# An attention pipeline on five engines: later places for rotary sums, query splits, U splits and the output product

## The diff under test

No operation is added or removed. With n the step:

- GpSimd: `rope_sum` of query n+3 instead of n+4 in step n; it and `tap_sum` stand ahead of the front end's work, and `normalise` behind it.
- ScalarE: `q_split` of query n+2 instead of n+3; `us_split` of a group stands behind the exponentials of its step, not at its start.
- VectorE: `us_rest` of a group goes from late in step 2m+5 to the start of step 2m+6; `q_rest` of query n+1 at the start of step n, instead of n+2 late in it; `z_norm` and `residual` stand later.
- TensorE: `output` of group m goes from step 2m+5 to step 2m+7.
- The DMA queue: the inverses go out before the swap of a step.

```diff
@@ TensorE, step @@
-                if n % 2 == 1 and 0 <= (n - 5) // 2 < GROUPS - 2:
-                    output((n - 5) // 2)
+                if n % 2 == 1 and 0 <= (n - 7) // 2 < GROUPS - 3:
+                    output((n - 7) // 2)
...
                 if n == LAST:
+                    output(GROUPS - 3)
                     turn_mx(Step(0, 0), 0)
@@ ScalarE, step @@
-                if n % 2 == 1 and 0 <= (n - 5) // 2 < GROUPS - 2:
-                    us_split((n - 5) // 2)
-                if n + 3 < LAST:
-                    q_split(n + 3)
+                if n + 2 < LAST:
+                    q_split(n + 2)
...
                 if n % 2 == 1 and s < TAPS and n < LAST:
                     tap_products(t, s)
+                if n % 2 == 1 and 0 <= (n - 5) // 2 < GROUPS - 2:
+                    us_split((n - 5) // 2)
@@ VectorE, step @@
-                if s == 4 and b >= 1:
-                    residual(b - 1)
+                if n % 2 == 0 and 0 <= (n - 6) // 2 < GROUPS - 2:
+                    us_rest((n - 6) // 2)
+                if n + 1 < LAST:
+                    q_rest(n + 1)
...
-                if s == 0 and 1 <= b < NB - 1:
-                    z_norm(t, 1, 1)
...
-                if s == 7 and more:
-                    z_norm(t, 2, 0)
...
-                if n % 2 == 1 and 0 <= (n - 5) // 2 < GROUPS - 2:
-                    us_rest((n - 5) // 2)
-                if 2 <= n + 2 < LAST:
-                    q_rest(n + 2)
...
+                if s == 0 and 1 <= b < NB - 1:
+                    z_norm(t, 1, 1)
+                if s == 7 and more:
+                    z_norm(t, 2, 0)
+                if s == 6 and 1 <= b:
+                    residual(b - 1)
@@ GpSimd, step @@
                 if n == 0:
                     x_rsqrt(t, 1)
+                if 2 <= s <= TAPS and n < LAST:
+                    tap_sum(t, s - 1)
+                if n + 3 < LAST:
+                    rope_sum(t, s + 3)
...
-                if 2 <= s <= TAPS and n < LAST:
-                    tap_sum(t, s - 1)
-                if n % 2 == 0 and 0 <= (n - 4) // 2 < GROUPS - 1:
-                    normalise((n - 4) // 2)
-                if n + LEAD < LAST:
-                    rope_sum(t, s + LEAD)
...
+                if n % 2 == 0 and 0 <= (n - 4) // 2 < GROUPS - 1:
+                    normalise((n - 4) // 2)
@@ DMA queue @@
+                if n % 2 == 1 and 0 <= (n - 3) // 2 < GROUPS:
+                    inverses_out((n - 3) // 2)
                 if n + LEAD < LAST:
                     swap(n + LEAD)
-                if n % 2 == 1 and 0 <= (n - 3) // 2 < GROUPS:
-                    inverses_out((n - 3) // 2)
```

More of the change, by code:

```diff
@@ L785, in _ @@
                 q_nope(t0, q, (Q, U, ST0, ST1)[q])
-            for n in range(3):
+            for n in range(2):
                 q_split(n)
@@ L1117, in _ @@
                 maxima(0, i)
-            q_rest(1)
             dve.wait_ge(x1_loaded, 16)
@@ L1265, in _ @@
             values_weights(0)
-            for q in range(LEAD):
+            for q in range(3):
                 rope_sum(t0, q)
```

## What the kernel has to compute

```python
q_latent = _layernorm(hidden_states @ q_a_w.T, q_a_ln_w, q_a_ln_b)
q_nope = (q_latent @ q_b_w.T).reshape(B, S, N_HEADS, D_NOPE)
q_rope = (q_latent @ q_rope_w.T).reshape(B, S, N_HEADS, D_ROPE)
...
q = jnp.concatenate([q_nope, q_rope], axis=-1)
k = jnp.concatenate([k_nope, jnp.broadcast_to(k_rope, (B, S, N_HEADS, D_ROPE))], axis=-1)
scores = jnp.einsum('bqhd,bkhd->bhqk', q, k) * scale
probs = jax.nn.softmax(scores, axis=-1)
attn = jnp.einsum('bhqk,bkhd->bqhd', probs, v)
attn = attn.reshape(B, S, N_HEADS * D_V)
return attn @ o_w.T
```

## Where the time went without the edit

| | |
|---|---|
| median of 3 runs | 848.28 us (847.81 to 852.87) |
| the profiled execution | 856.43 us, its span 854.6 us |
| TensorE busy | 762.8 us (89%) |
| VectorE busy | 504.3 us (59%) |
| ScalarE busy | 384.3 us (45%) |
| GpSimd busy | 276.3 us (32%) |
| mean granted TensorE clock | 0.945 |

### One profiled run, no edit

The page is one execution under the profiler, slowest core; times in us unless marked ns, Lnnn a source line. Parts: engine busy times, 40 slices in busy tenths (PEclk is TensorE's granted clock), DMA queues, the critical chain, the costliest instruction groups (busy, mean ns, idle before and its releaser), DMA issues.

```text
span 854.6 us, 13090 instructions
## 1 busy us (share of the span) xinstructions
PE 762.8 (89%) x4412; PEld 632.7 (74%) x4412; DVE 504.3 (59%) x1000; ACT 384.3 (45%) x728; POOL 276.3 (32%) x252
## 2 busy tenths in 40 slices
PE   8886878888888889887988889999999999999997
PEld 7764665766676667666666678888878888888886
DVE  3675667566677776866868553453556565345333
ACT  2345548365466474755756542323313333232322
POOL 6645455455456555554647210000000000000000
PEclk9887989788899998999999999999999999999999
DMA  9610131311311313113231121000000000000000
GB/s 271 203 20 22 30 101 33 93 40 45 85 40 41 100 39 94 41 42 93 47 101 46 45 82 55 1 0 0 1 1 1 0 1 1 2 25 16 9 25 25
DMA packets 51370, 40.95 MB, mean 48 GB/s; under 512 B 32304, under 2 KB 40112, under 8 KB 51056
## 3 DMA queue, kind: packets, MB, share of 16 engines
q1 hardware_dynamic: 49472, 36.21, 15.9%
q10 hardware_dynamic: 1840, 4.00, 1.3%
HBM read 26.16 MB, written 2.23 MB: 33 GB/s over the span
## 4 chain that ended last, share of the span: by engine, by line
PE 64%; DVE 15%; DMA 6%; issue 6%; POOL 3%; SPq 3%; ACT 3%; DVEq 0%; ACTq 0%; POOLq 0%
PE ps L77 18%; PE ps L78 17%; PE ps L79 17%; DVE negmax L884 3%; DVE sinq L908 3%; DMA turned<-sinq 3%; PE ps L402 3%; DVE Qt L909 3%; DVE Us_lo L796 2%; PE ps L280 2%; PE ps L379 2%; POOL Qt L1152 2%; DMA ctrl_s<-in_ctrl 1%; DMA wqb_s<-in_wqb 1%; SPq L1322 1%
## 5 line engine op out<-in xcount | busy, mean ns | idle before, releaser
L1152 POOL TENSOR_TENSOR Qt<-Qt,turned 128x512 f32<-128x512 f32 x64 | 82.6, 1293 | 147.0 <-DMA turned<-sinq 108.2
L1036 DVE SCALAR_TENSOR_TENSOR htmp<-ps,silu 128x512 f32<-128x512 f32 x64 | 44.3, 692 | 144.9 <-PE ps L79 135.0
L884 DVE TENSOR_REDUCE negmax<-ps 128x2 fp32r<-128x512 f32 x128 | 84.5, 685 | 63.9 <-PE ps L379 63.5
L603 ACT ACTIVATE H_hi<-htmp 128x512 fp32r<-128x512 f32 x80 | 50.6, 632 | 126.8 <-DVE htmp L1036 126.8
L77 PE MATMUL ps<-Bo_hi,Us_hi 128*128 128x256 f32 x128 | 46.3, 362 | 65.0 <-DVE Us_lo L796 65.0
L1241 POOL TENSOR_TENSOR mrstd<-mvare,half 128x4 f32<-128x4 f32 x12 | 16.0, 1332 | 269.5 <-DVE mvare L1013 269.5
L755 ACT ACTIVATE silu<-ps 128x512 f32<-128x512 f32 x80 | 47.9, 598 | 110.4 <-PE ps L79 110.4
L77 PEld LDWEIGHTS ps<-Bo_hi,Us_hi 128*128 128x128 f32 x128 | 30.4, 238 | 78.1 <-DVE Us_lo L796 78.1
L603 ACT ACTIVATE QT_hi<-Qt 128x512 fp32r<-128x512 f32 x64 | 43.1, 674 | 96.0 <-POOL Qt L1152 95.4
L1201 POOL TENSOR_TENSOR rows_s<-rows_s,sprod 128x768 f32<-128x768 f32 x40 | 74.0, 1849 | 2.9 <-ACT sprod L603 2.9
L652 ACT ACTIVATE E<-ps 128x512 f32<-128x512 f32 x128 | 71.6, 591 | 6.5 <-PE ps L79 3.6
(11 more groups left out here) (168 smaller groups left out, 2139.4 us busy)
## 6 DMA issues: line engine op xcount, KB each, us to landing
turned<-sinq SPq DMA_DIRECT2D x128, 64.0 KB, 2.0
rB<-rdram SPq DMA_DIRECT2D x64, 128.0 KB, 2.9
basis_s<-in_basis SPq DMA_DIRECT2D x8, 768.0 KB, 4.8
Wn<-rows_s SPq DMA_DIRECT2D x8, 384.0 KB, 3.3
wo_s<-in_wo ACTq DMA_DIRECT2D x1, 2048.0 KB, 8.7
QT_hi<-negmax SPq DMA_DIRECT2D x128, 1.0 KB, 2.0
out_x<-X SPq DMA_DIRECT2D x4, 512.0 KB, 2.9
wqb_s<-in_wqb SPq DMA_DIRECT2D x2, 768.0 KB, 9.6
```

Source lines behind the costliest of these rows:

```text
L603: return act.activation(dst, src, ACT.Copy, **kw)
L884: dve.tensor_reduce(negmax[:, n % 2, i, :], S1[i].rearrange("p (j k) -> p j k", k=SEQ), AX.X, ALU.max, negate=True).then_inc(max_done, 1)
L1036: dve.scalar_tensor_tensor(htmp[:, j % 2, :], mUP[:, j % 2, :], scalar, silu[:, j % 2, :], ALU.mult, ALU.mult).then_inc(h_done, 1)
L1152: pool.tensor_tensor(dst, dst, turned[:, dq % LEAD, :, :], ALU.add).then_inc(qtok_done, 1)
```

## Expected

TensorE was taken to pace the attention steps, idling 65.0 us for U's low half. Saving 1.3 us times 31.5 pairs, 41 us, less small new waits, gave about 40 us net and 808 us, between 790 and 832.

## On the chip

New time over old: 0.9742, so faster.

The changed kernel took 827.26 us (median of 4 runs, 825.26 to 832.44) where the kernel before took 849.68 us beside it: a ratio of 0.9742, with a 95% interval of 0.9685 to 0.9798. That is 22 us, or 2.6%, faster.

The account below looks back on a forecast made before the run.

Parts of the forecast that it names:

- the wait for U's low half: Attention steps, 75 to 500 us: TensorE idles 65.0 us before the output product; the most the change saves directly.
- one loop: In before, query, rotary, U's low half, output and the next row scores form one serial loop.
- a higher clock: TensorE's attention stretches, clock granted at 0.82 to 1.00: more than 65.0 us saved only where denser work lifts it.
- the other two cuts: Attention steps: GpSimd's 98.8 us wait for the swap DMA and ScalarE's 90.4 us for GpSimd are cut too.
- cuts all three: Attention steps: the change cuts TensorE's 65.0 us, GpSimd's 98.8 us and ScalarE's 90.4 us of waiting.
- No work is added or removed: Whole change: work stays the same, so 65.0 us of waiting is the most it saves directly.
- the sum: Whole kernel: 41 us saved, less perhaps 1 us in six batches of new waits, net about 40 us.
- 1.3 us a pair: Attention steps: saving per pair of steps, from 12.3 to 11.0 us, times 31.5 pairs, 41 us.
- The 12.3: Pace of before per pair of attention steps, from (472.4 - 85.2) / 63 = 6.15 us a step.
- the 11.0: Pace after per pair of attention steps: 10.3 us from a stretch at clock 1.00, plus 0.7 for latents.
- the late front end: VectorE's z normalisation stands later and a batch's last latents need its bank: perhaps 1 us in six batches.
- The other side: VectorE: U's low half and query rest delay maxima, rotary and next query; about 860 us; slower by over 1%: 0.04.

## Review

### Why the prediction was right in its direction and nearly twice too large in its sum

**Right: the wait for U's low half sets the pace of before, and goes.** The forecast said that query, rotary products, U's low half, output product and the next row scores form one loop, in which TensorE idles 65.0 us. In the changed kernel that wait is 3.4 us. With the output product moved two steps on and nothing else but the residual addition, which has to follow it, the kernel took 824.03 us against 848.5 before. **This is the main cause of the measured gain**, and it is the whole of it: the changed kernel took 827.26. The chain of waits of before shows the loop (start, us, what):

```profile
317.24 0.69 DVE Qt L909
317.94 0.03 issue
317.97 0.70 DVE Us_lo L796
318.67 0.04 issue
318.71 0.39 PE ps L77
```

Half of the gain of the two profiled executions came as a higher clock (0.945 to 0.968 on average; 0.946 to 0.966 in seven others of before and 0.968 to 0.976 in all four of the changed kernel): TensorE's busy time fell by 12.1 us for the same instructions, its idle time by 11.9. The forecast named this as what could come on top; it was needed to reach even 24 us.

**Wrong: the other two cuts were counted as slack that costs nothing.** The forecast said that the change "cuts all three" waits: TensorE's, GpSimd's for the DMA of the rotary halves (98.8 us), and ScalarE's for GpSimd (90.4 us). The last two did vanish, to 4.0 and 3.9 us, but to cut them was worth less than nothing: with the rotary sums and the high query splits one step later and nothing else, the kernel took 859.69 us, 1.1% slower. U's low half then took 1.15 us on average instead of 0.72: GpSimd's wait had kept its sums away from VectorE's subtractions. That this is the whole of the 1.1% is not shown.

**Wrong: the step that failed is "No work is added or removed".** No operation is, but durations changed. VectorE's busy time rose from 504.3 to 540.0 us. A subtraction with both operands in SBUF takes 0.69 us alone and, on average in the changed kernel, 1.92 us when it begins inside a spline sum of GpSimd; U's low half went from a mean of 0.72 to 1.50 us, the queries' from 0.85 to 1.08. TensorE then waits 36.4 us for VectorE at other places. With its 40 sums for the spline weights replaced by GpSimd powers of a tile of 128x6, with hardly any traffic in SBUF, the changed kernel took 775.11 us, and 776.3 with powers of 128x8 that held GpSimd for 1.65 us each, against 1.33 for those of 128x6 and 1.84 for a sum; the same exchange in the kernel before changed nothing (ratio 1.0007). So the traffic of these sums, where it now stands, costs about 52 us. The two kinds of subtraction account for 25.8 + 20.5 = 46.3 of the 48.4 us that VectorE's busy time fell, and the share of the longest chain of work that the queries' low halves hold fell from about 40 to 15 us. What remains open is how much of the 52 us passes through the subtractions in all: with the output product moved alone VectorE was busy only 513.2 us, and the time was still 824.03. That kernel keeps long waits for the rotary part (GpSimd 81.0 us for the DMA, ScalarE 98.2 us for GpSimd), and its longest chain of work runs through the swap DMA for about 38 us, against some 2 us in the changed kernel. So it is held by another limit; that removing this limit, with no collisions, would bring it down was not tried.

**Wrong: the sum.** It forecast about 40 us, and 22.4 were measured. Its saving of 1.3 us a pair of attention steps came from a pace of before of 12.3 us and one of 11.0 after. The 12.3 was got by dividing 387.2 us, from the first to the last low half of the queries in a row, by 63 steps. But that row counts 58 subtractions, as it had been cut at 75 us: six had already gone by. With the right division, 387.2 / 57 = 6.79 us, the pace is 13.6 a pair; from the first to the last maximum of the row scores (39.0 to 478.6 us), which includes the slow start, it is 2 x 439.6 / 63 = 14.0. Against the predicted 11.0 that would have promised 2.6 x 31.5 = 82 us, a time of about 766 us, below the stated 790 to 832. So it was luck that the measured 827.26 us fell inside the range: a saving taken at half its size stood against a cost of some 52 us that the forecast had at nothing. The change is worth about what the right division says only where the spline sums are off SBUF: with powers in place of the sums in both kernels, it brought the time from 847.58 to 775.11 us, 72 us less. The changed kernel needs 2 x 415.3 / 63 = 13.2 us a pair by the maxima (38.1 to 453.4 us); with the spline sums off SBUF it is 2 x 361.0 / 63 = 11.5 (37.3 to 398.3 us). So the 11.0, an estimate with 0.7 us for the latents that no row was given for, was near what is reached without these sums, and the change did not reach it.

**Too small: the late front end.** The forecast gave "perhaps 1 us in six batches" for the last latents of a batch. They wait 9.7 us in 6 batches, 1.7 at the longest, and the transposes behind the split keys 17.3 us, 7 times, which the forecast lacked. With the spline sums off SBUF these two are 3.4 and 4.6 us, so they too were for the most part VectorE's lateness.

**The other side did not come.** The forecast's strongest way to a loss was that U's low half and the query rest would stand ahead of the maxima, wait for ScalarE, and let the 65 us reappear, at about 860 us. VectorE does wait 25.0 us for ScalarE's half of U, and a part of the 65 us did reappear; but with the output product, the rotary sums and the high query splits moved as in the change and both subtractions left late in their step, the kernel took 825.2 us, the same time, so their place is not what costs.

### What to carry to other kernels

A wait on an engine off the critical path can be what keeps two engines apart: before cutting it, look at what the freed engine will run beside. In a kernel where GpSimd adds in SBUF, price each VectorE operation with two SBUF operands at its own length plus what is left of GpSimd's, and try an order in which such operations can't meet (which no run here did). And when a pace is read from a cut stretch, divide by the records in the stretch, not by the steps of the kernel.

### What the runs showed of the hardware

- A VectorE subtraction of 128x512 with both operands in SBUF, begun inside a GpSimd sum of 128x768, ended about 0.55 us after that sum: 0.69 us became 1.92 on average over 21 cases, at most 2.07. How long it got depends on how much of the sum was left: in before two such cases took 0.81 and 1.49 us. GpSimd's rotary sum took 1.73 us instead of 1.29 when it came second.
- Not every GpSimd operation that reads SBUF does this: inside powers of a 128x6 tile (1.33 us) the same subtraction took 0.69 us, 21 times of 21, and at most 0.694 us in all 32 cases of the kernel with the 128x8 tile. The Trainium skill, page "SBUF — State Buffer", section "SBUF: two separate sides", has whoever starts first hold the shared ports for the whole instruction; for the sums the trace agrees, for these powers, which read SBUF too, it does not, and the measurement decides.
- A short GpSimd power can be held up itself. Of the 24 powers of 128x2 in before, 23 took 0.70 to 0.72 us. In the changed kernel 14 of them began 0.16 us after a VectorE subtraction of 128x512 with two SBUF operands, and took 1.08 to 1.09 us; nine others took 0.70 to 0.71. The kernel with powers for the spline sums shows the same 14.
